# Vision tower with sparse attention and a mixture of experts: TensorE parts between slots of scores and transposes, and eight buffers on two queues in the last stage

**Profiler page.** One profiled execution on the slowest core, in us unless ns is written; L12 is line 12 of the kernel. 1 busy time (PEld: TensorE's weight loads), 2 busy tenths in 40 slices (PEclk: granted clock), 3 DMA queues, 4 the chain that ended last, 5 costly groups with the idle time before them and its releaser, 6 DMA issues.

```text
span 4788.1 us, 95050 instructions
## 1 busy us (share of the span) xinstructions
PE 3681.2 (77%) x23508; PEld 2985.1 (62%) x23508; DVE 3354.5 (70%) x14718; ACT 3252.3 (68%) x11822; POOL 2207.6 (46%) x4456
## 2 busy tenths in 40 slices
PE   4677778888888868888888886888888858787930
PEld 4555556666666657766666665776666646566830
DVE  2888888777787767777778777777777867651122
ACT  3877777777777757777777776777877747651223
POOL 4223345454545534545454553455545534354432
PEclk8777778888888978888888897888888868788975
DMA  3111123222323322322232332233222311124533
GB/s 41 24 19 24 24 47 64 53 54 58 63 61 63 62 35 59 63 57 51 56 63 62 63 63 33 59 63 62 48 56 61 63 31 48 49 60 125 150 98 105
DMA packets 826843, 280.03 MB, mean 58 GB/s; under 512 B 627214, under 2 KB 792785, under 8 KB 826388
## 3 DMA queue, kind: packets, MB, share of 16 engines
q1 hardware_dynamic: 782836, 233.91, 22.3%
q0 software_dynamic: 43552, 41.93, 5.2%
HBM read 204.71 MB, written 71.02 MB: 58 GB/s over the span
## 4 chain that ended last, share of the span: by engine, by line
PE 49%; ACT 23%; DVE 13%; issue 8%; SPq 2%; POOL 2%; DVEq 1%; DMA 1%; ACTq 0%; POOLq 0%; PEldq 0%
ACT signs L1286 13%; PE psM L1610 7%; PE psS L1510 7%; PE psM L1454 5%; PE psM L1598 5%; PE psX L1542 4%; PE psM L1599 4%; ACT E L1269 4%; DVE E L994 3%; ACT Pt L1301 3%; PE psM L1608 2%; PE psT L1525 2%; SPq L521 2%; PE psM L1652 2%; DVE work L942 2%
## 5 line engine op out<-in xcount | busy, mean ns | idle before, releaser
L1286 ACT ACTIVATE signs<-S,cur 121x196 bf16<-121x196 f32 (+1 forms) x3744 | 1671.4, 452 | 31.3 <-DVEq L932 30.6
L1510 PE MATMUL psS<-qk,qm 128*121 128x197 f32 (+1 forms) x2496 | 769.3, 476 | 217.5 <-ACT S L1259 212.5
L1510 PEld LDWEIGHTS psS<-qk,qm 128*121 128x121 f32 (+1 forms) x2496 | 635.6, 276 | 335.8 <-ACT S L1259 309.9
L763 POOL DMA_INDIRECT moe_sum<-my,ids_u x210 | 340.9, 1623 | 1069.0 <-issue 696.1
L1525 PE MATMUL psT<-ident,E 121*98 121x121 f32 (+1 forms) x2496 | 465.1, 322 | 448.8 <-DVE E L994 222.8
L1286 ACT ACTIVATION_READ_ACCUMULATOR signs<-S,cur 121x1 f32 (+1 forms) x3744 | 733.8, 196 | 0.0
L1525 PEld LDWEIGHTS psT<-ident,E 121*98 121x98 f32 (+1 forms) x2496 | 294.5, 149 | 603.0 <-DVE E L994 313.0
L994 DVE SCALAR_TENSOR_TENSOR E<-S,kth,E 121x196 f32<-121x196 f32 (+1 forms) x1248 | 505.3, 480 | 225.9 <-ACT E L1269 199.9
L1301 ACT ACTIVATE Pt<-psT 98x484 f32<-98x484 f32 (+1 forms) x672 | 361.0, 537 | 317.2 <-PE psT L1525 302.6
L942 DVE TENSOR_SCALAR_CACHE_REDUCE work<-S,cur 121x196 f32<-121x196 f32 (+1 forms) x1248 | 485.4, 406 | 95.2 <-issue 74.4
L1269 ACT ACTIVATE E<-S,nb 121x196 f32<-121x196 f32 (+1 forms) x1248 | 454.3, 447 | 62.0 <-issue 61.7
(11 more groups left out here) (293 smaller groups left out, 7315.7 us busy)
## 6 DMA issues: line engine op xcount, KB each, us to landing
w<-in_L_ffn_W_dram SPq DMA_DIRECT2D x105, 576.0 KB
w1A<-in_L_ffn_W_dram SPq DMA_DIRECT2D x105, 384.0 KB
xt<-in_x_dram SPq DMA_DIRECT2D x384, 98.0 KB
xin<-moe_in SPq DMA_DIRECT2D x105, 196.0 KB, 2.5
w1B<-in_L_ffn_W_dram SPq DMA_DIRECT2D x105, 192.0 KB
att_res<-h0s SPq DMA_DIRECT2D x32, 294.0 KB
hb<-att_res SPq DMA_DIRECT2D x32, 294.0 KB
moe_sum<-h SPq DMA_DIRECT2D x32, 294.0 KB
```

The lines of the kernel that those rows point to most:

```text
L1286: act.activation(signs[0:R, t % 2, :], S[0:R, g, t, 0:TOK], ACT.Sign, bias=cur[0:R, g, 0, t:t + 1], scale=-1.0, accum_out=bal[0:R, g, t:t ...
L1510: ins = pe.matmul(psS[jj % 2][0:R, i, :], qm[:].rearrange("p h n -> p (h n)")[:, t * TR:t * TR + R], qk[:, 1, :], start=True, stop=True)
```

**Timings so far.**

| | before |
|---|---|
| median of 3 runs | 4790.45 us (4789.24 to 4800.23) |
| profiled execution's own time / its span | 4790.27 us / 4788.1 us |
| busy share PE, DVE, ACT, POOL | 77%, 70%, 68%, 46% |
| 2000 to 3000 us: TensorE busy, granted clock (of full speed) | 823.23 us, 0.86 |
| 4500 to 4550 us (expert tail): TensorE busy, granted clock, DMA | 49.69 us, 1.00, 146 GB/s |
| 4650 to 4700 us (last stage): ACT busy, DMA share, DMA | 14.87 us, 0.35, 103 GB/s |
| last stage, from its first load to the end of the span | 4602.29 to 4788.1 us |

**Computes.**

```python
h = layer_norm(layer_norm(patches(x)) @ W + b)            # 64 x 196 x 192
qkv = (h @ W_qkv + b_qkv)                                  # 12 heads of 16
w = q @ k.T * 16 ** -0.5                                   # per image and head 196 x 196
kth = top_k(w, 78)[..., -1:]
attn = softmax(where(w >= kth, w, min_val))
h = layernorm(h + (attn @ v) @ W_proj + b_proj)
logits = h @ Wg + bg                                       # 8 experts
gates = softmax(top_k(logits, 2))                          # zero for the other six
ffn = sum(gates[e] * (relu(h @ W1[e] + b1[e]) @ W2[e] + b2[e]) for e in range(8))
return layernorm(h + ffn)
```

**Change tried.**

`down` is issued in seven parts of two matmuls, one behind each slot of scores, where it stood behind all slots. `tokens` is issued in six parts of two matmuls, one behind each of the first six slots of transposes of P, and `project` in four parts behind the first four slots of its period, where both stood ahead of the transposes. The order in which the PSUM banks are taken is the same. In the last stage the buffers are eight instead of four and lie in the SBUF space of the scores; SyncE stores the first image of each pair, and ScalarE's queue the second, right behind its normalisation. The fills of unused expert rows wait for the end positions alone, and no longer for the whole table of the expert tail.

```diff
@@
+NR = 8
@@
-        res = sb("res", [BT, 4, NB, EMB])
-        stB = sb("stB", [BT, 4, NB, 6])
...
+        stB = sb("stB", [BT, NR, NB, 6])
...
+        res = S[:].rearrange("p g t n -> p (g t n)")[0:BT, 0:NR * NB * EMB].rearrange("p (q b e) -> p q b e", b=NB, e=EMB)
...
@@ sync
-            sp.wait_ge(tab_ok, 1)
+            sp.wait_ge(end_ok, 1)
             for e in range(EX):
                 row = sp.value_load(end_i[0:1, e:e + 1], min_val=0, max_val=EX * REG - MT)
                 sp.dma_start(xs[bass.ds(row, MT)].rearrange("(b p) n -> p b n", p=128), zeros[:]).then_inc(fill_ok, 16)
...
             sp.wait_ge(scat, 16 * 2 * NB * PAIRS)
+            sp.wait_ge(tab_ok, 1)
...
             def store(k, q):
+
                 sp.wait_ge(out_ok, k + 1)
                 sp.sem_inc(passed, 1)
-                for im in range(2):
-                    for hf in range(2):
-                        dst = out[bass.ds(2 * k + im, 1), hf * BT:(hf + 1) * BT, :]
-                        sp.dma_start(dst.rearrange("o (h w) e -> w (o h) e", w=SIDE), res[:, q, 2 * im + hf, :]) \
-                          .then_inc(out_dma[q], 16)
+                for hf in range(2):
+                    dst = out[bass.ds(2 * k, 1), hf * BT:(hf + 1) * BT, :]
+                    sp.dma_start(dst.rearrange("o (h w) e -> w (o h) e", w=SIDE), res[:, q, hf, :]).then_inc(out_dma[q], 16)
...
-            for q in range(4):
+            for q in range(NR):
                 back(q, q)
-            with sp.Fori(0, PAIRS // 4 - 1) as m:
-                for q in range(4):
-                    k = 4 * m + q
+            with sp.Fori(0, PAIRS // NR - 1) as m:
+                for q in range(NR):
+                    k = NR * m + q
                     store(k, q)
-                    if q >= 2:
-                        sp.wait_ge(out_dma[q - 2], 64 * (m + 1))
+                    if q >= 3:
+                        sp.wait_ge(out_dma[q - 3], 64 * (m + 1))
                         sp.sem_inc(passed, 1)
-                        back(k + 2, q - 2)
-                for q in range(2, 4):
-                    k = 4 * m + q
+                        back(k + NR - 3, q - 3)
+                for q in range(NR - 3, NR):
                     sp.wait_ge(out_dma[q], 64 * (m + 1))
                     sp.sem_inc(passed, 1)
-                    back(k + 4, q)
+                    back(NR * m + NR + q, q)
...
@@ vector
             one(dve.tensor_copy(end_i[:], posf[0:1, NB, :]))
+            dve.sem_inc(end_ok, 1)
@@ scalar
+            with act.Fori(0, PAIRS // NR) as m:
+                for q in range(NR):
+
+                    act.wait_ge(rsB_ok, NR * m + q + 1)
                     for b in range(NB):
                         ins = act.activation(res[:, q, b, :], res[:, q, b, :], ACT.Identity, bias=nmB[:, q, b:b + 1],
                                              scale=rsB[:, q, b:b + 1])
                     ins.then_inc(out_ok, 1)
+                    act.wait_ge(out_ok, NR * m + q + 1)
+                    act.sem_inc(passed, 1)
+                    for hf in range(2):
+                        dst = out[bass.ds(2 * (NR * m + q) + 1, 1), hf * BT:(hf + 1) * BT, :]
+                        act.dma_start(dst.rearrange("o (h w) e -> w (o h) e", w=SIDE), res[:, q, 2 + hf, :]) \
+                           .then_inc(out_dma[q], 16)
@@ -1444,16 +1453,17 @@
                                                ident[0:BT, 0:BT])
                     ma_done(ins, banks["xt", i, c], ma_free, free.add(), NC)
 
-            def tokens(k, i, b0):
-                bank = ma_wait(b0)
-
-                pe.wait_ge(ma_free, free.now())
-                for b in range(2):
-                    dst = bank[0:BT, b * EMB:(b + 1) * EMB]
-                    for c in range(NC):
-                        ins = pe.matmul(dst, xT[:, c, b * BT:(b + 1) * BT],
-                                        w_tok[:, CH * (c % 2) + c // 2, :], start=(c == 0), stop=(c == NC - 1))
-                ma_done(ins, b0, y_evac, 2 * k + i + 1, 2, y_full)
+            def tokens(k, i, b0, j):
+
+                if j == 0:
+                    ma_wait(b0)
+                    pe.wait_ge(ma_free, free.now())
+                for n in (2 * j, 2 * j + 1):
+                    b, c = n // NC, n % NC
+                    ins = pe.matmul(psM[b0][0:BT, b * EMB:(b + 1) * EMB], xT[:, c, b * BT:(b + 1) * BT],
+                                    w_tok[:, CH * (c % 2) + c // 2, :], start=(c == 0), stop=(c == NC - 1))
+                if j == NC - 1:
+                    ma_done(ins, b0, y_evac, 2 * k + i + 1, 2, y_full)
 
             def transposes(src, k, done, banks):
                 for part, w in ((0, 128), (1, 64)):
@@ -1543,17 +1553,19 @@
                                                 start=(odd == 0 and f == 0), stop=(odd == 1 and f == 1))
                 ins.then_inc(ov_full, 1)
 
-            def project(k, banks):
-                pe.wait_ge(ot_ok, GROUPS * k + GROUPS)
-                for im in range(2):
-                    bank = ma_wait(banks["att", im])
-                    for hf in range(2):
-                        tok = slice(hf * BT, (hf + 1) * BT)
-                        dst = bank[0:BT, hf * EMB:(hf + 1) * EMB]
-                        half = slice(64 * im, 64 * im + 64)
-                        pe.matmul(dst, ot[:, im, tok], wpA[:], start=True, stop=False)
-                        ins = pe.matmul(dst, ot[half, 2, tok], wpC[half, :], start=False, stop=True)
-                    ma_done(ins, banks["att", im], att_ok, 2 * k + im + 1, 2, att_full)
+            def project(k, im, hf, b0):
+
+                if im == 0 and hf == 0:
+                    pe.wait_ge(ot_ok, GROUPS * k + GROUPS)
+                if hf == 0:
+                    ma_wait(b0)
+                tok = slice(hf * BT, (hf + 1) * BT)
+                dst = psM[b0][0:BT, hf * EMB:(hf + 1) * EMB]
+                half = slice(64 * im, 64 * im + 64)
+                pe.matmul(dst, ot[:, im, tok], wpA[:], start=True, stop=False)
+                ins = pe.matmul(dst, ot[half, 2, tok], wpC[half, :], start=False, stop=True)
+                if hf == 1:
+                    ma_done(ins, b0, att_ok, 2 * k + im + 1, 2, att_full)
 
             def logits(k, b0):
                 pe.wait_ge(h1t_ok, 2 * k + 2)
@@ -1599,20 +1611,24 @@
                     ins = pe.matmul(bank[:, h * MT:(h + 1) * MT], w1B[:, r, col], mxB[:, 0], start=False, stop=True)
                 ma_done(ins, b0, mh_ok, 3 * s + c // 2 + 1, 9)
 
-            def down(s, r, b0):
-
-                pe.wait_ge(mh_ok, 3 * s + 3)
-                bank = ma_wait(b0)
-                for b in range(XB):
-                    dst = bank[:, b * EMB:(b + 1) * EMB]
-                    pe.matmul(dst, ones_row[:], b2r[:, r, :], start=True, stop=False)
-                    for c in range(HC):
+            def down(s, r, b0, j):
+
+                if j == 0:
+                    pe.wait_ge(mh_ok, 3 * s + 3)
+                    ma_wait(b0)
+                for n in (2 * j, 2 * j + 1):
+                    b, c = n // (HC + 1), n % (HC + 1) - 1
+                    dst = psM[b0][:, b * EMB:(b + 1) * EMB]
+                    if c < 0:
+                        pe.matmul(dst, ones_row[:], b2r[:, r, :], start=True, stop=False)
+                    else:
                         ins = pe.matmul(dst, mh[:, c, b * 128:(b + 1) * 128], w2[:, r, c, :], start=False,
                                         stop=(c == HC - 1))
-                ins.then_inc(my_full, 1)
-                pe.wait_ge(my_full, s + 1)
-                pe.sem_inc(ma_full, 1)
-                last_take[b0] = (my_ok, s + 1, 3)
+                if j == HC:
+                    ins.then_inc(my_full, 1)
+                    pe.wait_ge(my_full, s + 1)
+                    pe.sem_inc(ma_full, 1)
+                    last_take[b0] = (my_ok, s + 1, 3)
 
             def tail_turn(t):
 
@@ -1681,9 +1697,9 @@
                 for j in range(SLOTS):
                     if has_after:
                         scores(*after, j)
-                if has_step(kk, g, -1):
-                    past, r, _ = step_of(k, kk, g, -1)
-                    down(past, r, bank["down", g])
+                    if has_step(kk, g, -1):
+                        past, r, _ = step_of(k, kk, g, -1)
+                        down(past, r, bank["down", g], j)
                 if has_step(kk, g):
                     s, r, u = step_of(k, kk, g)
                     turn(s, r, u, bank["turn", g])
@@ -1711,16 +1727,16 @@
                         up(s, r, u, c, bank["up", g, c])
                 if has_before:
                     flag(*before)
-                if g == 1 and pair_ok(kk - 1):
-                    project(k - 1, bank)
                 if g == 2 and pair_ok(kk - 1):
                     pe.wait_ge(h1_ok, k)
                     transposes(h1, k - 1, h1t_ok, (bank["h1t", 0], bank["h1t", 1]))
-                if some:
```

(71 more changed lines are left out.)

**Outcome.** Change in run time: -0.49%.

The changed kernel takes 4766.92 us in the median of five runs, against 4789.9 us before: ratio 0.9951, 95% interval 0.9936 to 0.9965. The span of the profiled execution is 4765.2 us.

A forecast was written before the change was run, and what follows sets the result against it. The pair loop's path was taken to alternate between TensorE and ScalarE. Gains of 110 (second product), 30 (tokens), 10 (projection) and 70 us (last stage) make 220, less 20 taken back: 200 us less, 4590 us, range 4480 to 4695.

The forecast's parts named there:

- the one on the tokens: Pair loop: without the token block ahead of them, transposes begin 0.5 us earlier for each of 64 images, 30 us gained.
- The second product: Pair loop: two of its seven parts fit in the wait ahead of the third score slot, 1.3 us for 86 steps, 110 us.
- The projection: Pair loop: in parts it gains 10 us, as it stands where ScalarE's exponentials end last.
- The last stage: End of kernel: eight buffers and 64 stores a queue cut 186 us to an estimated 115 us, 70 us less.
- The way named as the strongest to a slower kernel: Pair loop: the second product's parts delay ScalarE's first count and VectorE's masks, 96 periods lose 1.5 us net, 4865 us.
- the 20 us that the sum took back: Pair loop: 20 us deducted because ScalarE's first count ends behind the interleaved second product and delays VectorE's next guess.
- The way named to a much faster one: TensorE: more of the 57 us of idle is filled and its granted clock rises from 0.86, time towards 4450 us.

**Why the prediction was wrong: tokens in parts made VectorE wait.**

**The main cause.** The forecast was 4590 us, 200 us less than before; measured were 4766.92 us, 23 us less. The step that failed is the one on the tokens: it held that without the block of token matmuls the transposes would begin 0.5 us earlier for each of 64 images, a gain of 30 us. In the changed kernel the token product in parts costs 111 us, 1.7 us an image; that is 141 of the 177 us by which the forecast was off. With the token product alone put back into one block ahead of the transposes, the kernel takes 4655.79 us. For the larger part the cause is VectorE: it takes each image's token product behind its masks and ahead of its next first guess. Before the change that product was ready by then. In parts it ends with the sixth slot of transposes, which themselves follow the masks, so VectorE stands still for 3.2 to 4.9 us an image (24.0 us in 400 us), and all its later work of the period comes late, down to the attention outputs `ot`, for which TensorE then waits up to 8.3 us at a time (24.8 us in 400 us; with the tokens in one block 15.4 us, at most 3.9 us at a time). The waits, 2000 to 2400 us of the changed kernel (engine, line waited for: us in total, times, longest us):

```profile
PE psT L1535 <- DVE E L996: 35.8, 12, 3.9
...
PE psM L1610 <- DVE ot L1007: 24.8, 3, 8.3
...
DVE h L1050 <- PE psM L1463: 24.0, 6, 4.9
...
ACT signs L1289 <- DVEq L934: 14.1, 3, 4.7
```

That this wait matters was shown by moving VectorE's step behind its guess and its third count, with the tokens still in parts: the kernel then takes 4684.85 us, so 82 of the 111 us come back. The same move with the tokens in one block takes 4685.9 us, 30 us more than without it, so the move is no gain in itself. In the first three pairs, in which no second product runs, the whole loss comes back: they take 119.3 us each as changed, 115.5 us with the move, and 116.1 us with the tokens in one block. In later pairs a part stays (in mid-run, away from pairs in which VectorE searches rows again): 129.7 us as changed, 127.9 to 129.2 us with the move, 126.3 us with the tokens in one block. What holds that rest is open; TensorE's longer wait for masks, which the move leaves at 35.4 us in 400 us, is a candidate that was not tried. The equal totals of the two moved kernels are in part chance, since the one with the block also ran at 129.7 us a pair in its first part.

**How the step went wrong.** The sum asked what stands on the path at the place where the token matmuls are taken away, and found the exponentials and masks beside them, which was right: TensorE's wait for masks went from 8.2 us to 35.8 us in 400 us, and is 18.7 us with the tokens alone put back. So the block had filled a wait that is there anyway. The parts did fill TensorE's waits for ScalarE's copies of P (20.9 us with the tokens in one block, 1.0 us in parts), but more was lost elsewhere. The sum did not ask who reads the product, and when. The program names the reader (VectorE's `h<-psM`), and the trace before shows it directly behind the masks, at 2132.19 us, where these end: once the product is later than the masks, VectorE waits.

The Trainium skill says in "PSUM — Partial Sum Buffer", section "Engine vs sequencer instructions", that VectorE's queue is strict FIFO. The trace agrees: nothing of VectorE's later work runs in the 4.86 us for which it stands still at one image's product.

**The second product.** 110 us were forecast from two of its seven parts in each step filling the wait ahead of the third score slot; with that part and the last stage alone the kernel takes 4635.58 us, 99.6 us less than with the last stage alone. The wait that was to be filled, for ScalarE's copies of scores (23.1 us in 400 us before, 24.0 us with the last stage alone), is gone there. The place was right and the size nearly so, though TensorE's granted clock fell (0.84 against 0.88 in 1000 to 1700 us), which the sum did not have.

**The projection.** In parts it was to gain 10 us; it costs 20.2 us (4655.79 us with it and the second product in parts, 4635.58 us with the second product alone), though in mid-run a pair of images takes 126.3 us in both. TensorE's wait for masks early in the run (310 to 770 us) triples with it, from 10.6 to 30.6 us; which engine's later work loses by it was not tried.

**The last stage.** With eight buffers and stores on two queues it was to take 115 us, 70 us less; 43 us came (185.8 to 142.5 us), since that estimate left out ScalarE's own order. ScalarE's timeline in the last stage of the changed kernel (start us, us, engine, line, operation [idle before <- releaser]):

```profile
4680.58 1.86 ACT L1414 ACTIVATE S<-S,nmB,rsB 98x192 f32<-98x192 f32 x4 [2.23 <-issue]
4682.71 1.85 ACTq L1421 DMA_DIRECT2D out_dram<-S  x2
4684.67 1.86 ACT L1414 ACTIVATE S<-S,nmB,rsB 98x192 f32<-98x192 f32 x4 [2.23 <-issue]
4686.80 1.85 ACTq L1421 DMA_DIRECT2D out_dram<-S  x2
```

Each pair takes 4.09 us: four normalisations, 1.86 us, and then 2.23 us in which ScalarE issues its two stores and waits for its own work; 32 x 4.09 = 131 us of the 142.5 us. The term that was missing is those 2.23 us on the engine that also computes. With the new last stage and fills alone, the kernel takes 4735.16 us, 52.7 us less than before. The further 10 us arise ahead of the last stage; by the trace they are the earlier fills, which the sum had left at nothing (TensorE's wait for the first rows of the expert tail is 14.8 us instead of 23.5 us).

The Trainium skill says in "DMA: Bandwidth & Descriptors", section "Issuing engines are not separate DMA queues", that issuing from several engines only saves the sequencer's time for starting a DMA, usually small beside the DMA. The trace agrees with what is saved, and here it was not small: nearly all stores of 75 KB took 0.82 to 0.87 us to start, and 128 of them stood on one queue, an estimate of 105 to 111 us of the old last stage's 185.8 us.

**The way named as the strongest to a slower kernel,** that ScalarE's first count ends late behind the second product and holds VectorE, did not happen: with that product in parts VectorE's wait for counts is 16.5 us in 400 us, against 28.6 us before, so the 20 us that the sum took back for it were not lost. VectorE was delayed all the same, but by the tokens. **The way named to a much faster one,** that filled idle time brings a higher granted clock, did not come: where the idle time was filled and the kernel was fastest (4635.58 us) the clock was 0.84 in 1000 to 1700 us, against 0.88 before, and the changed kernel had 0.90 and was slower.

**The sum as measured,** each part added to those ahead of it: last stage and fills -52.7, second product -99.6, projection +20.2, tokens +111.1 us, together -21.0 us. The four add up by the way they are taken, and their sizes depend on that order: with the second product and the projection in blocks the tokens in parts cost 177.7 us, and why they cost more there is open.

**What to carry to other kernels.**

Before a block of matmuls is cut into parts and spread behind another block, look up who reads its result and how long that reader waits today: if it takes the result at once and works in order, the spread delays everything behind it, however well the parts fill the writer's gaps (here 20 us of 400 us were filled, and the kernel lost 111 us). A block that stands ahead of a wait for another engine may already be free; take away only blocks that stand on the path. An engine that both computes and issues stores pays for each store in its own time (here 2.23 us of 4.09 us a pair, with the wait for its own results).

**What the runs showed of the hardware that was not expected.**

The time of one pair of images in mid-run was the same to 0.1 us in kernels that differ in their waits: 129.7 us before, with the last stage alone, and as changed, though TensorE was 32.9 us less busy in 1000 to 1700 us of the last. Windows of before, then of the changed kernel (columns: busy us of PE, PEld, DVE, ACT, POOL, each with its count; granted clock; DMA share; GB/s):

```profile
1000.00:1700.00 700.00, 590.63 (x3909) 481.56 (x3911) 543.36 (x2395) 532.77 (x1957) 350.56 (x709) 0.88 0.28 59
```

```profile
1000.00:1700.00 700.00, 557.72 (x3888) 462.18 (x3887) 547.47 (x2386) 541.00 (x1975) 362.44 (x733) 0.90 0.29 60
```

Two kernels took 126.3 us (the second product in parts, with and without the projection), and one, with VectorE's late order and the tokens in one block, went from 129.7 to 126.3 us a pair in mid-run, behind a pair in which VectorE searched rows again, with no change in its program. In the changed kernel's steady pairs the granted clock falls from 2.4 to 1.2 GHz and rises again at the same places of each pair: it is 0.57 in 2101 to 2105 us, behind 6 us in which TensorE was busy for 2.83 us, and 1.00 in 2119 to 2123 us; one pair later it is 0.50 in 2230.9 to 2234 us, behind 6.2 us with 2.96 us busy, and 1.00 in 2249 to 2253 us. Whether the loop keeps step with those changes, and so can hide a gain or a loss of a microsecond or two in a pair, is open: no run took the clock away.
